# Cross-attention and tree feed-forward on one core: group 3 masked from its first step, with group 2's stages for it moved to earlier slots

### What is the reference?

```python
x = x + xattn(layernorm(x), ctx)     # 8-head FFT autocorrelation, top 9 lags, softmax, weighted rolls, Wo
x = x + ffn(layernorm(x))

def fff(x, node_w, node_b, w1, b1, w2, b2):        # three trees: q, k, v
    cur = 0
    for _ in range(4):                              # depth 4: 16 leaves of 64 units
        score = dot(x, node_w[cur]) + node_b[cur]
        cur = 2 * cur + 1 + (score >= 0)
    sel = one_hot(cur - 15, 16)
    hidden = relu(einsum('nd,ldh->lnh', x, w1) + b1) * sel      # only the chosen leaf counts
    return einsum('lnh,lho->no', hidden, w2) + sel @ b2

def ffn(x):
    q, k, v = fff(x, *q_), fff(x, *k_), fff(x, *v_)
    return softmax(q @ k.T / sqrt(128)) @ v
```

### What was edited?

Group 3 becomes masked from step 0. Group 2 has a table of its own, EARLY, in which its stages for group 3 stand one to four slots sooner, and GpSimd's cast of group 3's leaves (take_leaves) stands behind step 15 of group 2 instead of behind its last step. One more half-tree of masks is loaded for group 3. ScalarE's second relu pass is added for the first four steps of a masked group, and the first second-layer matmul of a group waits for leaf_sel itself.

```diff
--- before.py
+++ after.py
@@ -47,6 +47,11 @@
              residual=10, mean1=11, rstd1=12, norm1=13, xturn=14, split=15, route=16, decide=17, path=18, select=19,
              x=5, q=7, prod=(8, 9), corr=11, top=14, less8=15, scores=18, smax=20,
              ninth2=18, ninth2_off=21, weigh2=22)
+
+
+EARLY = dict(LATER, turn=0, wspec=2, prod2=(3, 4), agg=5, scale=6, outproj=7, residual=8, mean1=9, rstd1=9,
+             norm1=10, xturn=11, split=12, route=12, decide=13, path=14, select=15)
+AT = (FIRST, LATER, EARLY, LATER)
 AHEAD = 4
 BUFFERS = 6
 HID_BANKS = 3
@@ -109,7 +114,7 @@
     for g in range(GROUPS):
         for s in range(STEPS):
             ordinals[g, s] = None
-            if s >= (PAIRS if g == 0 else HALF_TREE):
+            if s >= (PAIRS, HALF_TREE, HALF_TREE, 0)[g]:
                 n += 1
                 ordinals[g, s] = n
     return ordinals
@@ -365,6 +370,8 @@
 
             for g in range(GROUPS):
                 store_leaves(g)
+                if MASKED[g, 0] is not None:
+                    load_masks(g, 0, 0)
                 if g > 0:
                     load_masks(g, 0, 1)
                 load_masks(g, 1, 0)
@@ -463,7 +470,9 @@
                 for s in range(STEPS):
                     if MASKED[g, s] is not None:
                         subtract_high(g, s)
-                if g + 1 < GROUPS:
+                    if g == 2 and s == AT[g]["select"]:
+                        take_leaves(3)
+                if g < 2:
                     take_leaves(g + 1)
 
                 if g == 0:
@@ -643,6 +652,8 @@
                     pe.wait_ge(sel_w_done, TREES + 1)
                     if tree == 2:
                         pe.wait_ge(mlp_done, TREES * g + 1)
+                    if tree == 0:
+                        pe.wait_ge(leaf_sel_done, g + 1)
                     if g > 0 and tree == 0:
 
                         pe.wait_ge(v_turned, g)
@@ -707,7 +718,7 @@
             def group(g):
                 j = g + 1 if g + 1 < GROUPS else None
                 i = g + 2 if g + 2 < GROUPS else None
-                at = FIRST if g == 0 else LATER
+                at = AT[g]
                 for s in range(STEPS):
                     if s + AHEAD < STEPS:
                         hidden_units(g, s + AHEAD)
@@ -897,12 +908,16 @@
                         take_probs(g)
                     if s + AHEAD < STEPS:
                         relu_full(g, s + AHEAD)
+                    if j is not None and s in (STEPS - AHEAD, STEPS - AHEAD + 1):
+                        relu_full(j, s + AHEAD - STEPS)
                 take_output(g, 2)
                 if j is not None:
                     relu_hi(j, AHEAD - 2)
                     take_turned_v(g)
+                    relu_full(j, AHEAD - 2)
                     relu_hi(j, AHEAD - 1)
                     take_probs(g)
+                    relu_full(j, AHEAD - 1)
                 else:
                     act.wait_ge(v_half_turned_ps[0], 1)
                     copy(v_sb[:, 0:2], by_seq(hid_ps[0])[:, 0:2]).then_inc(v_half_turned[0], 1)
```

### Where does the old version spend its time?

How to read it: one execution, slowest core, us unless ns; L and a number is a source line. 1 busy time by engine, 2 the same in 40 slices (tenths; PEclk the granted TensorE clock), 3 DMA queues, 4 the chain that set the end, 5 groups by cost and what they waited for, 6 DMA issues and landing times.

```text
span 231.3 us, 3562 instructions
## 1 busy us (share of the span) xinstructions
PE 216.1 (93%) x1109; PEld 174.5 (75%) x1113; DVE 158.5 (69%) x412; ACT 142.0 (61%) x284; POOL 137.9 (60%) x131
## 2 busy tenths in 40 slices
PE   7888887999999989999999989999989999999983
PEld 6877785887888667778887667878857878788862
DVE  2759877796669984686699777685796536555522
ACT  3337663665735477586455697475648675888861
POOL 4291808587655557965565576088457722989850
PEclk9999999999999999999999999999999999999999
DMA  6999000029200000774300000972100029530001
GB/s 194 331 294 323 4 0 0 20 67 206 76 19 1 0 0 20 156 160 93 94 0 0 0 3 24 229 170 70 28 0 0 0 73 212 146 92 0 3 0 45
DMA packets 19171, 18.24 MB, mean 79 GB/s; under 512 B 1360, under 2 KB 18032, under 8 KB 19152
## 3 DMA queue, kind: packets, MB, share of 16 engines
q1 hardware_dynamic: 18960, 17.83, 31.1%
q10 hardware_dynamic: 192, 0.18, 0.3%
HBM read 16.56 MB, written 1.44 MB: 78 GB/s over the span
## 4 chain that ended last, share of the span: by engine, by line
PE 65%; DVE 19%; ACT 8%; issue 6%; DVEq 1%; POOL 0%; another core or an unknown queue 0%; POOLq 0%
PE hid_ps L626 7%; PE hid_ps L627 7%; PE hid_ps L625 7%; PE mlp_ps L655 7%; PE mlp_ps L661 6%; PE mlp_ps L656 6%; DVE gated L1138 4%; ACT w_raw L862 2%; ACT masked_hi L840 2%; PE mlp_ps L481 2%; PE turn_ps L539 2%; PE hid_ps L634 2%; PE turn_ps L691 2%; PE turn_ps L540 2%; PE turn_ps L508 2%
## 5 line engine op out<-in xcount | busy, mean ns | idle before, releaser
L458 POOL TENSOR_TENSOR masked_lo<-gated,masked_hi 128x512 fp32r<-128x512 f32 x76 | 97.2, 1291 | 61.4 <-ACT gated L846 60.4
L840 ACT ACTIVATE masked_hi<-gated 128x512 fp32r<-128x512 f32 x76 | 47.9, 630 | 52.3 <-DVE gated L1138 52.2
L1138 DVE SCALAR_TENSOR_TENSOR gated<-hid_ps,b_col,w_raw 128x512 f32<-128x512 f32 x76 | 56.1, 747 | 29.6 <-PE hid_ps L627 26.5
L846 ACT ACTIVATE gated<-gated 128x512 f32<-128x512 f32 x76 | 47.0, 618 | 0.0
L655 PE MATMUL mlp_ps<-masked_hi,w_hi 128*128 128x512 f32 x96 | 41.0, 427 | 0.0
L625 PE MATMUL hid_ps<-x_hi,w_hi 128*128 128x512 f32 x96 | 38.9, 405 | 0.0
L661 PE MATMUL mlp_ps<-masked_lo,w_hi 128*128 128x512 f32 x96 | 38.0, 396 | 0.0
L626 PE MATMUL hid_ps<-x_lo,w_hi 128*128 128x512 f32 x96 | 38.0, 395 | 0.0
L627 PE MATMUL hid_ps<-x_hi,w_lo 128*128 128x512 f32 x96 | 37.8, 394 | 0.0
L656 PE MATMUL mlp_ps<-masked_hi,w_lo 128*128 128x512 f32 x96 | 37.8, 394 | 0.0
L433 POOL TENSOR_TENSOR w_lo<-w_raw,w_hi 128x1024 fp32r<-128x1024 f32 x6 | 14.2, 2383 | 14.7 <-DVE x_norm L992 6.2
(11 more groups left out here) (143 smaller groups left out, 325.3 us busy)
## 6 DMA issues: line engine op xcount, KB each, us to landing
w_raw<-leaf_rows_dram SPq DMA_DIRECT2D x38, 256.0 KB, 4.6
w_raw<-w_dram SPq DMA_DIRECT2D x6, 512.0 KB, 8.3
ctx_sb<-ctx_dram SPq DMA_DIRECT2D x4, 256.0 KB, 6.3
out_dram<-x_all SPq DMA_DIRECT2D x3, 256.0 KB, 2.3
x_all<-x_dram SPq DMA_DIRECT2D x2, 256.0 KB, 4.6
x_all<-x_dram SPq DMA_DIRECT2D x1, 512.0 KB, 10.0
sel_raw<-sel_rows_dram SPq DMA_DIRECT2D x1, 432.0 KB, 9.6
leaf_rows_dram<-sel_raw SPq DMA_DIRECT2D x4, 96.0 KB, 1.7
```

The lines of the kernel that those rows point to most:

```text
L458: nc.gpsimd.tensor_tensor(masked_lo[:, s % BUFFERS], gated[n % GATED_BUFFERS][:], masked_hi[:, s % BUFFERS].bitcast(F32), ALU.subtract).th ...
L840: nc.scalar.activation(masked_hi[:, s % BUFFERS], source, ACT.Relu).then_inc(masked_hi_done, 1)
L846: nc.scalar.activation(buf, buf, ACT.Relu).then_inc(gated_relu_done, 1)
L1138: nc.vector.scalar_tensor_tensor(gated[n % GATED_BUFFERS][:], hid_ps[s % HID_BANKS][:], b1_col[:, s:s + 1], masks[load % MASK_BUFFERS][:, ...
```

### What were the times without the change?

| quantity | value |
|---|---|
| time, median of 3 | 233.6 us (232.92 to 233.66) |
| profiled execution | 233.16 us, span 231.3 us |
| TensorE (PE) busy | 216.1 us, 93% |
| VectorE (DVE) busy | 158.5 us, 69% |
| ScalarE (ACT) busy | 142.0 us, 61% |
| GpSimd (POOL) busy | 137.9 us, 60% |
| granted TensorE clock | full (1.00) |
| chain that ended last | PE 65%, DVE 19%, ACT 8%, issue 6% |

### What was expected?

TensorE was taken to bound the kernel where the change acts; -0.93 (matmuls) + 1.4 (route) + 0.7 (copy of V) + 0 (x_norm) = +1.2 us, less about 0.3 for overlap, gave 234.5 us, range 232.7 to 236.0.

### What happened to the run time?

Change in run time: +1.0%.

| quantity | before | after |
|---|---|---|
| time, median | 233.56 us (6 runs, 232.92 to 233.66) | 235.94 us (6 runs, 235.32 to 236.27) |
| profiled execution | 233.16 us, span 231.3 us | 236.27 us, span 234.5 us |
| TensorE busy | 216.1 us | 216.1 us |
| ScalarE busy | 142.0 us | 144.3 us |
| GpSimd busy | 137.9 us | 143.3 us |

The ratio is 1.0103 (1.0083 to 1.0122), so +2.4 us (1.9 to 2.8) of 233.56 us. Both profiled spans include a start that differs from execution to execution: the first route of group 0 began at 36.78 us before and at 37.09 us after, though the same instructions lie ahead of it. So I read lengths inside the changed stretch, not the spans alone. TensorE's busy time is no guide either: both profiles hold 1109 matmul records, though the weight loads went from 1113 to 1109, so some matmul records are missing before the change.

The account below looks back on a forecast made before the run.

Parts of the forecast that it names:

- Four matmuls fewer, 0.93 us credited in full: Group 3's first four steps: four selector matmuls removed, all on TensorE's path, 4 x 0.233 us, counted as -0.93 us.
- The copy of V 0.7 us later: End of group 2: one added relu pass and the later gated input precede ScalarE's copy, adding 0.7 us on the path.
- The route one slot behind the turn of x2, +1.4 us: Group 2: TensorE has about 1.4 us of work before it wants x_hi; group 0's same spacing idled 1.38 us; adds 1.4 us.
- The wait before x_norm, about 0 net: Group 2's second half: TensorE's 1.02 us wait becomes 1.6 us, or nearly none without long VectorE passes; about 0 net.
- the slow VectorE pass would return: VectorE's chain before x_norm: whether long passes (1.24 us) come back was left open; without them the wait nearly vanishes.
- GpSimd's work fits its gap, so its place is free: GpSimd: four more subtractions (1.29 us each) fit its 9 us gap; no term added to the sum.
- 0.3 us taken off for overlap of the waits: Sum of the terms: +1.2 us reduced by about 0.3 us for what overlaps between the waits.

### Why was the prediction right in direction and too small?

The main cause, outright: group 3's first four steps saved TensorE 0.93 us of matmuls, but ScalarE's queue at the end of group 2 held the copy of V until about 1 us later, so that TensorE waited 1.8 us for it instead of 0.24 us. (V is the third tree's output, which ScalarE copies and TensorE then turns, that is, transposes.) This took the saving back and more: with the masked steps alone the kernel took +0.8 us (ratio 1.0033, 1.0015 to 1.0052). The moved stages cost the larger rest: with them alone it took +1.9 us (ratio 1.0081, 1.0056 to 1.0107). Of that, 1.4 us stand at the route, which now comes one slot behind the turn of x2. (x2 is the input of group 3's trees; the route is its product with the node weights, which chooses the leaves.)

Together they made 235.94 us of 233.56 us, +2.4 us, where 234.5 us, +0.9 us over the 233.6 us known then, was forecast. The time lies inside the stated range of 232.7 to 236.0 us.

- **Four matmuls fewer, 0.93 us credited in full: this step failed.** The prediction added -0.93 us for the matmuls and +0.7 us for the later copy of V as if both counted. Three of the four (0.70 us) lie ahead of TensorE's wait for V, and that wait ends when ScalarE is done, not when TensorE is: TensorE came to it earlier and waited longer. The 0.7 us was a shift of the copy's absolute time, with the shorter matmuls already in it: the gating pass (0.75 us) and the relu pass (0.52 us) it named make 1.3 us, and 0.8 us less the two selector matmuls ahead of them. Only the fourth matmul, 0.23 us, was left as a gain. With the masked steps alone TensorE turned V at 189.86 us instead of 188.85 us, and the span grew by 0.8 us: 1.0 - 0.23.
- **The copy of V 0.7 us later: right cause, too small.** In that kernel it began at 189.20 us instead of 188.18 us, 1.0 us later, of which 0.1 us was there already at x_norm. The terms were as named: the relu pass of group 3's step 1 waits for a gating pass, and a second relu pass (0.52 us) stands in front of the copy. TensorE's wait grew from 0.24 to 1.8 us. With that relu pass behind the copy it was 1.29 us, and with the exponentials behind it too there was no wait for V. The Trainium skill, "PSUM — Partial Sum Buffer", section "Engine vs sequencer instructions", calls ScalarE's queue strict FIFO; the trace agrees, as the copy, whose place is behind that relu pass, began at 189.20 us behind the pass's 188.68 us.
- **The route one slot behind the turn of x2, +1.4 us: right.** Read off group 0, which has this spacing and idled 1.38 us; group 2 idled 1.20 us after the change and not at all before, and from start to start the route lost 1.36 us. With the route one slot later, on top of a later cast of the leaves, the wait was gone and the span 1.4 us shorter (231.8 against 233.2 us), with nothing in its place.
- **The wait before x_norm, about 0 net: right.** 1.02 us before, 1.13 us after. The prediction left open whether the slow VectorE pass would return; one of 1.22 us did, and for that case it had said 1.6 us. The chain before had a second one, of 0.66 us instead of 0.16 us, that did not return. So about 0 came out partly by luck.
- **GpSimd's work fits its gap, so its place is free: wrong by 0.3 us.** The early cast made GpSimd wait 3.64 us for leaf_sel with subtractions queued behind it. With the cast two steps later that wait was gone and the stretch from the route to the turn of V 0.3 us shorter, while V's wait stayed 1.80 us.
- **0.3 us taken off for overlap of the waits: wrong.** TensorE goes through the waits one after the other, and removing the route's wait did not lengthen V's (1.81 and 1.80 us). They add.
- **Missed:** the turn of the lag weights in slot 0 and their spectrum in slot 2, one slot sooner each. ScalarE's copy between them stands behind a masked step that waits for group 2's first masks. A 0.20 us wait for that copy came in the profiled execution of the change and of both kernels with V's copy moved (0.21 and 0.18 us), and in none of the other kernels. Where it came, the stretch from group 1's route to the spectrum was 21.5 to 21.6 us instead of 21.2 us. In these three the masked step's VectorE pass, waiting for the masks, began 5.3 us behind the turn of group 1's V, in the other kernels with moved stages 4.7 to 5.0 us. With the masked steps alone, where the spectrum stood a slot later, it began as late, at 5.4 us, and TensorE did not wait. By these traces the moved stages used up the slack for late masks; no run delayed the masks alone, and why they landed late in some profiled executions is open.

The sum by distances between starts in the changed kernel: route +1.36, x_norm +0.11, lag_wT and the matmul behind its spectrum +0.47, backlog +0.3, V's wait +1.58, matmuls -0.93: +2.9 us. The profiled spans, starts set equal, differ by 2.9 us. The medians differ by 2.4 us: the sum is for two profiled executions, the slowest of the six after and the second fastest of the six before.

### What carries over to other kernels?

Work removed from an engine ahead of a wait that another engine ends is no gain; it only lengthens the wait (here 0.70 of 0.93 us). Follow the chain that ends the wait, find when it ends in absolute time, and count either that shift or the removed work, never both. A slot distance between producer and consumer that already idles elsewhere in the kernel (1.38 us in group 0) is a price list for moving the same pair there. An instruction that waits for its input in an in-order queue holds up all that stands behind it: GpSimd's early cast stood for 3.64 us and cost 0.3 us. Read what a wait costs from start to start, not from its idle time alone (1.36 against 1.20 us at the route).

### What did the runs show of the hardware?

One VectorE pass over 128 x 4 elements took 1.2 us instead of 0.16 us. In the changed kernel's timeline it ends together with a GpSimd subtraction that began 0.09 us before it:

```profile
165.77 1.30 POOL L465 TENSOR_TENSOR masked_lo<-gated,masked_hi 128x512 fp32r<-128x512 f32 x1 [1.65 <-ACT gated L857]
165.86 1.22 DVE L997 TENSOR_TENSOR newton<-rstd 128x4 f32<-128x4 f32 x1
167.12 0.16 DVE L999 SCALAR_TENSOR_TENSOR newton<-newton,var_eps 128x4 f32<-128x4 f32 x1
```

Before the change it was another pass of the same chain (L987, 169.71 us for 1.24 us) beside a subtraction from 169.65 us for 1.29 us. Both passes read two SBUF operands. This pass lies ahead of x_norm, so about 1 us of VectorE's chain there is time blocked beside GpSimd. It came back in every profiled kernel, on one of the two passes; that it stalls because of GpSimd is read from the coinciding ends, and no run removed it. The Trainium skill, "SBUF — State Buffer", section "Who interferes with whom", states that a VectorE instruction with two SBUF inputs contends with a GpSimd instruction that reads SBUF, and calls the shared port pair an exclusive lock. The trace agrees: the two ended at 167.07 and 167.08 us. A pass with one SBUF operand can be hit as well: the scaling of the row maxima (s_bias, 128 x 4) took 0.95 us instead of 0.17 us in the changed kernel, among GpSimd's subtractions:

```profile
186.46 0.95 DVE L1172 TENSOR_SCALAR s_bias<-s_max 128x4 f32<-128x4 f32 x1
```
